# Attention scores on two 64-row groups of the array, maximum and exp matmuls alternating

**Trace summary.** How to read it: one execution, slowest core, us unless ns; L and a number is a source line. 1 busy time by engine, 2 the same in 40 slices (tenths; PEclk the granted TensorE clock), 3 DMA queues, 4 the chain that set the end, 5 groups by cost and what they waited for, 6 DMA issues and landing times.

```text
span 704.6 us, 20385 instructions
## 1 busy us (share of the span) xinstructions
PE 616.9 (88%) x5816; PEld 395.2 (56%) x5817; DVE 498.5 (71%) x1432; ACT 409.2 (58%) x974; POOL 437.4 (62%) x923
## 2 busy tenths in 40 slices
PE   3599999999999999899999999999999993499992
PEld 1355555655555655555555555555555542499992
DVE  3457776676777777887788878787887845277773
ACT  2055655555556555566666666666666671377772
POOL 7055666556566677735576777777775575177774
PEclk9999999999999999999999999999999996599997
DMA  4565664444444443444344434443333301433320
GB/s 120 104 151 149 169 155 108 102 111 93 93 107 98 96 95 94 93 95 101 86 94 101 102 100 100 100 98 98 97 87 87 68 27 44 139 88 89 88 73 12
DMA packets 76985, 68.89 MB, mean 98 GB/s; under 512 B 10916, under 2 KB 67895, under 8 KB 76928
## 3 DMA queue, kind: packets, MB, share of 16 engines
q1 hardware_dynamic: 68016, 56.55, 34.7%
q0 software_dynamic: 2960, 6.91, 2.7%
q10 hardware_dynamic: 5952, 4.73, 2.3%
HBM read 44.34 MB, written 22.69 MB: 95 GB/s over the span
## 4 chain that ended last, share of the span: by engine, by line
PE 65%; issue 7%; ACT 7%; POOL 6%; DVE 5%; DMA 5%; SPq 2%; ACTq 1%; DVEq 0%; POOLq 0%
PE ps_acc L546 14%; PE ps_exp L516 10%; PE ps_max L479 8%; PE ps_x L597 4%; PE ps_max L740 4%; ACT probs L778 3%; PE ps_acc L752 3%; PE ps_acc L607 3%; DMA qk_ops<-zero_rows 3%; PE ps_mv L570 2%; PE ps_acc L621 2%; PE ps_mv L752 2%; PE ps_max L490 2%; PE ps_exp L740 2%; PE ps_max L492 2%
## 5 line engine op out<-in xcount | busy, mean ns | idle before, releaser
L945 DVE TENSOR_REDUCE negmax<-ps_max 128x2 f32<-128x512 f32 (+1 forms) x448 | 304.5, 686 | 128.6 <-PE ps_max L479 49.4
L778 ACT ACTIVATE probs<-ps_exp 128x512 f32<-128x512 f32 x448 | 263.5, 597 | 161.6 <-PE ps_exp L516 161.2
L516 PE MATMUL ps_exp<-qk_ops 128*128 128x256 bf16 (+1 forms) x1024 | 172.3, 261 | 1.2 <-ACT probs L778 0.6
L479 PE MATMUL ps_max<-qk_ops 128*128 128x256 bf16 x768 | 148.2, 275 | 16.3 <-DMA qk_ops<-zero_rows 8.0
L546 PE MATMUL ps_acc<-probs,v_aug 128*32 128x256 f32 (+1 forms) x2048 | 150.4, 365 | 10.0 <-POOL probs L1299 7.9
L1299 POOL TENSOR_SCALAR_AFFINE_SELECT probs<-probs 128x256 f32<-128x256 f32 (+1 forms) x192 | 91.8, 487 | 83.5 <-ACT probs L778 83.1
L516 PEld LDWEIGHTS ps_exp<-qk_ops 128*128 128x128 bf16 x1024 | 84.0, 98 | 54.5 <-ACT probs L778 18.9
L479 PEld LDWEIGHTS ps_max<-qk_ops 128*128 128x128 bf16 x768 | 65.6, 99 | 50.5 <-DVE negmax L945 18.4
L546 PEld LDWEIGHTS ps_acc<-probs,v_aug 128*32 128x32 f32 x2048 | 40.4, 108 | 62.3 <-issue 41.6
L1479 POOL DMA_INDIRECT out_dram<-zout,tokens x39 | 39.2, 1006 | 19.7 <-issue 10.5
L597 PE MATMUL ps_x<-xT,w_in 128*128 128x256 f32 x128 | 42.9, 422 | 0.9 <-ACT xT L803 0.9
(11 more groups left out here) (145 smaller groups left out, 1032.6 us busy)
## 6 DMA issues: line engine op xcount, KB each, us to landing
parts_dram<-parts SPq DMA_DIRECT2D x32, 384.0 KB, 4.2
qk_ops<-parts_dram SPq DMA_DIRECT2D x64, 192.0 KB
qk_ops<-parts_dram SPq DMA_DIRECT2D x64, 128.0 KB
trow<-rows_dram SPq DMA_DIRECT2D x39, 130.0 KB, 2.1
qk_ops<-parts_dram SPq DMA_DIRECT2D x64, 64.0 KB
xin<-in_L_attn_x_dram SPq DMA_DIRECT2D x16, 128.0 KB, 2.2
xres<-in_L_attn_x_dram SPq DMA_DIRECT2D x16, 128.0 KB, 2.3
w_all<-in_L_ffn_w_dram ACTq DMA_DIRECT2D x8, 256.0 KB, 2.9
```

The source lines that it names most:

```text
L479: last = nc.tensor.matmul(bank[:, a * S:(a + 1) * S], q_ops[:, r, h, blk * P:(blk + 1) * P], k_ops[:, r, h, :], start=(a == 0), stop=(a == ...
L516: last = nc.tensor.matmul(bank[:, w * nq:(w + 1) * nq], k_ops[:, r, h, kb * P:(kb + 1) * P], q_ops[:, r, h, q0:S], start=(w == 0), stop=(w ...
L778: nc.scalar.activation(probs[:, hf, u], ps_exp[u % 2][:], ACT.Exp, scale=SCALE).then_inc(exp_done, 1)
L945: nc.vector.tensor_reduce(dst, src, AX.X, ALU.max, negate=True).then_inc(max_reduced, 1)
```

**Old kernel.**

- median of 3 executions: 703.64 us (702.32 to 704.71)
- profiled execution, span: 704.6 us
- PE busy: 616.9 us (88%), 5816 matmuls
- PEld busy: 395.2 us (56%)
- DVE busy: 498.5 us (71%)
- ACT busy: 409.2 us (58%)
- POOL busy: 437.4 us (62%)
- chain that ended last, by engine: PE 65%, issue 7%, ACT 7%, POOL 6%, DVE 5%, DMA 5%

**Computes.**

```python
# layer 0, B=16, S=256, D=128, H=16, HD=8
q, k, v = (split_heads(x @ W) for W in (Wq, Wk, Wv))
scores = einsum('bhqd,bhkd->bhqk', q, k) / sqrt(HD)
scores = where(causal, -inf, scores)
x = layernorm(x + einsum('bhqk,bhkd->bhqd', softmax(scores), v) @ Wo + bo)
# layer 1: layernorm, attention without a mask, residual,
# layernorm, gate, one of 8 experts by argmax (128 -> 512 -> 128), residual
x = layernorm(x + ffn(x))
```

**Patch.** The eight heads of a half are laid out as two groups of four, at partitions 0 to 50 and 64 to 114 of the operand tile, so that a score matmul contracts over 48 or 51 rows of one 64-row group. In unit u the maximum matmuls use group u % 2 and the exp matmuls the other, and the two kinds are issued in turn, after both units' waits. The causal mask, an identity matmul over 128 rows before, becomes two matmuls over 64 rows. The zero rows and their DMA are gone, since the maximum pass contracts over 48 rows alone; the operands of a half come by six DMAs instead of three and that one, and the maxima by two instead of one. The four probability-times-value groups are issued as two pairs, at units 5 and 1, and in layer 0 the units hold other blocks of the scores than before. The GpSimd split of the maxima writes the two groups apart. (Constants and tile sizes that follow from this are left out of the diff.)

```diff
                 heads = slice(hf * HH, (hf + 1) * HH)
-                to = 0
-                for n_parts in (3, 2, 1):
...
-                sp.dma_start(qk_ops[PAIR_ROWS:M_ROWS, r, 0].rearrange("s h t -> s (h t)"), zero_rows[:]).then_inc(ops_in[r], 16)
+                for grp in range(G):
+                    heads = slice(hf * HH + grp * HG, hf * HH + (grp + 1) * HG)
+                    to = grp * ROWS_G
+                    for n_parts in (3, 2, 1):
+                        n_rows, apart = n_parts * HD, (2 * TERMS - n_parts) * HD
+                        pair = bass.AP(src.tensor, src[0:1, heads].offset, [[H * S, n_rows], [apart * H * S, 2], [1, HG * S]])
+                        sp.dma_start(qk_ops[to:to + n_rows, r].rearrange("p t h s -> p t (h s)"), pair).then_inc(ops_in[r], 16)
+                        to += n_rows
...
-                sp.dma_start(qk_ops[PAIR_ROWS:M_ROWS, r, 0].rearrange("s h t -> s (h t)"), m_rows[:, hf]).then_inc(m_in[r], 16)
+                for grp in range(G):
+                    to, m0 = grp * ROWS_G + PAIR_ROWS, grp * TERMS * HG * BLK
+                    sp.dma_start(qk_ops[to:to + TERMS, r, 0].rearrange("s h t -> s (h t)"),
+                                 m_rows[m0:m0 + TERMS * HG * BLK, hf]).then_inc(m_in[r], 16)
...
+            def max_parts(l, u):
+                return 2 if l == 1 else (4 if u < 4 else 6)
...
+            def max_matmul(i, par, n, hf, u, a):
+                l, p, grp = layer_of(n + 1), (par + 1) % 2, u % 2
+                r, n_parts = 2 * p + hf, max_parts(l, u)
+                bank = ps_max[u % 2]
+                at, end = grp * ROWS_G, grp * ROWS_G + PAIR_ROWS
...
+                if a < nh:
+                    h = (2 * (u // 2 % 2) if nh == 2 else 0) + a
+                    last = nc.tensor.matmul(bank[:, a * nk:(a + 1) * nk], q_ops[at:end, r, h, blk * P:(blk + 1) * P],
+                                            k_ops[at:end, r, h, 0:nk], start=(a == 0), stop=(a == n_parts - 1),
+                                            skip_group_check=True)
+                else:
+                    lo = a - nh
+                    cols = bank[:].rearrange("p (a s) -> p a s", a=nh)[:, :, nk - P + lo * ROWS_G:nk]
+                    mask = causal_g[at:at + ROWS_G, 0:P - lo * ROWS_G].unsqueeze(1).to_broadcast([ROWS_G, nh, P - lo * ROWS_G])
+                    last = nc.tensor.matmul(cols, shifted_b[at:at + ROWS_G, (1 - lo) * ROWS_G:(1 - lo) * ROWS_G + P], mask,
+                                            start=False, stop=(a == n_parts - 1), skip_group_check=True)
...
+            def exp_matmul(i, par, n, hf, u, w):
+                l, grp = layer_of(n), 1 - u % 2
+                r, nw = 2 * par + hf, exp_parts(l, u)
+                bank = ps_exp[u % 2]
+                at, end = grp * ROWS_G, grp * ROWS_G + M_ROWS
...
+                last = nc.tensor.matmul(bank[:, w * nq:(w + 1) * nq], k_ops[at:end, r, h, kb * P:(kb + 1) * P],
+                                        q_ops[at:end, r, h, q0:S], start=(w == 0), stop=(w == nw - 1),
+                                        skip_group_check=True)
...
             def probs_v(i, par, n, d, hf, g):
-                a, kb = g // 2, g % 2
-                last_unit = (2 * g + 1) if l == 1 else (1, 2, 4, 5)[g]
+                a, kb = (g // 2, g % 2) if l == 1 else (g % 2, g // 2)
+                last_unit = (2 * g + 1) if l == 1 else (1, 3, 5, 5)[g]
...
             def step(i, par, n, hf):
...
-                    if is_job(n + 1) and u < UNITS[layer_of(n + 1)]:
-                        max_unit(i, par, n, hf, u)
+                    scored = is_job(n + 1) and u < UNITS[layer_of(n + 1)]
+                    raised = is_job(n) and u < UNITS[layer_of(n)]
+                    if scored:
+                        max_wait(i, par, n, hf, u)
+                    if raised:
+                        exp_wait(i, par, n, hf, u)
+                    for a in range(6):
+                        if scored and a < max_parts(layer_of(n + 1), u):
+                            max_matmul(i, par, n, hf, u, a)
+                        if raised and a < exp_parts(layer_of(n), u):
+                            exp_matmul(i, par, n, hf, u, a)
                     late = (n, 0) if hf == 1 else (n - 1, 1)
-                    if is_job(late[0]) and u in (0, 1):
...
+                    if is_job(late[0]) and u == 1:
+                        for g in (2, 3):
+                            probs_v(i, par, n, late[0] - n, late[1], g)
                     if is_job(n) and u < UNITS[layer_of(n)]:
-                        exp_unit(i, par, n, hf, u)
-                        early = {3: 0, 5: 1} if layer_of(n) == 0 else {3: 0, 5: 1, 7: 2}
-                        if u in early:
-                            probs_v(i, par, n, 0, hf, early[u])
+                        if u == 5:
+                            for g in (0, 1):
+                                probs_v(i, par, n, 0, hf, g)
```

More of the change, by code:

```diff
@@ L46 @@
 M_ROWS = PAIR_ROWS + TERMS
-LOAD_DMAS = 4
+LOAD_DMAS = 6
+G = 2
+HG = HH // G
+ROWS_G = P // G
 UNITS = (6, 8)
@@ L134, in seq_postln_kernel @@
         ident_b = sb("ident_b", [P, P], BF16)
-        causal_b = sb("causal_b", [P, P], BF16)
+        causal_g = sb("causal_g", [P, P], BF16)
+        shifted_b = sb("shifted_b", [P, P + ROWS_G], BF16)
         below_b = sb("below_b", [P, P], BF16)
-        ones_b = sb("ones_b", [P, P], BF16)
-        zero_rows = sb("zero_rows", [TERMS, HH * S], BF16)
+        ones_b = sb("ones_b", [P, P + ROWS_G], BF16)
         eps = sb("eps", [P, 1])
@@ L165, in seq_postln_kernel @@
         rest = sb("rest", [P, 2, S])
-        qk_ops = sb("qk_ops", [P, 4, 2, HH, S], BF16)
+        qk_ops = sb("qk_ops", [P, 4, 2, HG, S], BF16)
         q_ops, k_ops = qk_ops[:, :, 0], qk_ops[:, :, 1]
@@ L169, in seq_postln_kernel @@
         negmax = sb("negmax", [P, 2, HH, BLK])
-        m_rest = sb("m_rest", [P, HH * BLK])
-        m_parts = sb("m_parts", [P, TERMS, HH * BLK], BF16)
+        m_rest = sb("m_rest", [P, G, HG * BLK])
+        m_parts = sb("m_parts", [P, G, TERMS, HG * BLK], BF16)
         m_rows = sb("m_rows", [TERMS * HH * BLK, 2, P], BF16)
@@ L330, in seq_postln_kernel @@
         N_CONSTS = 6 + 2 + 2 + 3 + 2 + 2
-        CONST_STEPS = 19
+        CONST_STEPS = 22
         IDENT_STEPS = 3
@@ L391, in load_ops @@
                 else:
[L392 removed]
                     hold(sp, consts_ready, CONST_STEPS)
[L395 to L405 removed]
+                src = parts_dram[p].rearrange("s d h t -> (s d) h t")
+                for grp in range(G):
[6 more added lines that the diff above has]
+                        to += n_rows
             def load_max(i, par, n, d, hf):
@@ L463, in _, with max_wait @@
         def _(pe):
-            def max_unit(i, par, n, hf, u):
+            def max_parts(l, u):
+                return 2 if l == 1 else (4 if u < 4 else 6)
+            def max_wait(i, par, n, hf, u):
                 k, p = n + 1, (par + 1) % 2
@@ L474, in max_unit @@
                     pe.wait_ge(max_reduced, done - 1)
-                if l == 1 or u < 4:
[L476 to L486, removed]
-                else:
[L488 to L493, removed]
-                                            skip_group_check=True)
@@ L495, in max_unit @@
-                last.then_inc(max_scored, 1)
-            def exp_unit(i, par, n, hf, u):
+            def max_matmul(i, par, n, hf, u, a):
[3 more added lines that the diff above has]
+                at, end = grp * ROWS_G, grp * ROWS_G + PAIR_ROWS
+                if l == 1 or u < 4:
+                    blk, nh, nk = (u // 4 if l == 1 else 1), 2, S
+                else:
+                    blk, nh, nk = 0, 4, P
+                if a < nh:
+                    h = (2 * (u // 2 % 2) if nh == 2 else 0) + a
+                    last = nc.tensor.matmul(bank[:, a * nk:(a + 1) * nk], q_ops[at:end, r, h, blk * P:(blk + 1) * P],
+                                            k_ops[at:end, r, h, 0:nk], start=(a == 0), stop=(a == n_parts - 1),
+                                            skip_group_check=True)
+                else:
[4 more added lines that the diff above has]
+                                            start=False, stop=(a == n_parts - 1), skip_group_check=True)
+                if a == n_parts - 1:
+                    last.then_inc(max_scored, 1)
@@ L499, in exp_unit, with exp_wait @@
+            def exp_wait(i, par, n, hf, u):
                 l = layer_of(n)
@@ L501, in exp_unit, with exp_parts @@
                 done = unit_base(2 * i + par, l) + hf * UNITS[l] + u
-                bank = ps_exp[u % 2]
                 if u == 0:
-                    pe.wait_ge(m_in[r], 16 * (i + 1))
+                    pe.wait_ge(m_in[r], 16 * G * (i + 1))
                 if not (n == 0 and hf == 0 and u < 2):
                     pe.wait_ge(exp_done, done - 1)
+            def exp_parts(l, u):
+                return 2 if l == 1 or u < 4 else 4
```

(59 more changed lines are left out.)

6 lines of the change are left out of this document (removed).

**After the run.** New time over old: 1.064, so slower.

The changed kernel took 750.24 us (median of 4 executions, 745.31 to 762.11) beside 703.80 us before: a ratio of 1.064, interval 1.0596 to 1.0684. It is slower by 46 us, where 38 us less was forecast. (Medians are over all executions; ratios leave out those that were disturbed, so a ratio can differ a little from the quotient of the medians.)

A forecast was written before the change was run, and what follows sets the result against it. TensorE was taken to bound both layers; of 94 us possible savings (56, 28 and 10), less shape changes, VectorE's limit and load waits, about 28 us in layer 1 and 10 in layer 0 remained: 666 us, 8 in 10 between 638 and 700.

The forecast's parts named there:

- matmuls on different row groups might overlap: Layer 1 score units: streaming for 512 columns instead of 1,024 saves at most 56 us over 16 units in 16 slots.
- the maximum side alone sets the time of a layer 0 half: Layer 0 score matmuls: 6,144 columns a half remain of 8,192, saving 0.88 us a half, 28 us over 32 halves.
- VectorE's busy share, 0.80 of its time: Layer 1: VectorE keeps its work, so the layer cannot shrink below 0.80 of its time.
- 28 us of gain there and 10 in layer 0: Savings taken after costs and bounds: about 28 us in layer 1 and 10 us in layer 0.
- changes of array shape: Some ten full-array blocks a slot between score units: an estimated 0.1 us each way, costing 60 us at worst.
- Pairs of value groups: Probability-times-value groups issued in pairs: four entries of 0.09 us saved a slot, some 10 us.
- SyncE's two loads of maxima: Before a half's exp matmuls: two loads instead of one of 0.73 us, with waits expected in layer 0.
- The way in which it might end slower: Groups do not overlap: layer 0 streams 14 us more, shape changes add cost, about 725 us; chance of slower 0.12.
- the rivals: Outcomes other than faster (0.82): the same 0.06, slower 0.12, the strongest way to slower being groups that do not overlap.

**Why the prediction was wrong.**

**The main cause is TensorE's clock.** The changed kernel ran at 2.4 GHz for only part of its two layers: a mean granted clock of 0.85 between 100 and 560 us, 138 us at 1.2 GHz, where the kernel before stayed at 1.00. Two mends that leave the overlap, the loads and the pairs in place (row groups widened by rows of zeros, and filler matmuls in layer 0's one long wait) brought the clock to 0.97 and took away 42 of the 46 us: 708.65 us beside 704.71 us before.

**Fewer rows of the array in use brought the clock down, and that is shown. That TensorE's waits did so as well is likely, but not separated from rows.** The kernel before contracted its scores over 128 rows, 77 of them zeros on the query side. With just these 77 rows left out it took 1152.04 us instead of 702.71, at half clock through both layers although TensorE hardly ever stood still (0.9 us of waits from 60 to 1000 us). In the changed kernel 48 and 51 rows are in use at a time when the two kinds overlap; with 61 and 64 (the added rows all zeros) it took 724.35 us instead of 750.24. And 128-row fillers put into TensorE's waits, with the rows left at 48 and 51, gave 724.85 us; with the wider rows, fillers in layer 0's one long wait took that layer's clock from 0.87 to 1.00. Each of the changed kernel's 18 falls between 100 and 560 us came shortly behind a wait of 0.9 us or more. But the fillers end a wait by work on all 128 rows, so they do not say which of the two counts. The Trainium skill ("TensorE: Matmul & The Clock Gate", What's actually happening) says that the gate is set "based on how busy the PE has been recently". The waits agree with that. The kernel with 51 rows, busy 200.00 of 200 us at half clock, does not, if busy means the time that matmuls run; the measurement decides.

**Step by step.**

- The forecast said that matmuls on different row groups might overlap. They do: two pairs of 256 columns within 0.12 us. Right.
- It said that afterwards the maximum side alone sets the time of a layer 0 half, at 0.22 us for 512 columns, and took the same rate for layer 1. This is the step that failed: it priced every column at the clock of the kernel before, and read the rows of zeros as free to drop. The clock is not in the sum at all. The runs showed 138 us at half clock in its place, and two matmuls of 256 columns at 0.40 us instead of 0.22 in the kernel before with its rows of zeros left out.
- It bounded layer 1 by VectorE's busy share, 0.80 of its time, and inside that bound took 28 us of gain there and 10 in layer 0. The first is mis-sized: with the groups widened, the layer 1 slots that stayed at full clock took 17.8 to 18.1 us, against 18.1 to 18.3 before. 0.3 us times 16 slots is 5 us. In layer 0, with fillers in the waits, thirteen slots at full clock took 15.8 us on average against 16.5 for the same slots before, some 11 us in 16 slots, as forecast. Both together are 16 us, where 38 was forecast.
- It put changes of array shape at 0.1 us each way around some ten full-array blocks a slot, 60 us at worst. About right in size: at full clock the block of two transpositions costs 0.08 us more on the way in and 0.15 us more on the way out than before the change. At ten blocks in each of 32 slots, and this block's 0.23 us for each, that is an estimated 74 us of TensorE time, so these changes took most of what the overlap saved there. No run took them out alone.
- Pairs of value groups were to save 10 us. At full clock a pair of layer 1 takes 1.00 us after an entry of 0.09 us; two single groups took 2 x (0.57 + 0.09) = 1.32 us. That is 0.23 us a pair, 15 us of TensorE time for the 64 pairs of that layer, more than forecast, but time that TensorE then spent waiting. Undoing most of the pairs made the kernel slower still, 787.69 us.
- SyncE's two loads of maxima were to cost waits in layer 0. They cost TensorE 1.1 us in all in the changed kernel, and 7.4 us with both mends.
- The way in which it might end slower was to be that the groups fail to overlap. They did overlap, and it ended slower because of the clock, which was not among the rivals.

**Where the expected gain went.** With the clock mended TensorE had some 30 us less to do from 100 to 560 us (402.99 us busy against 432.14), fillers counted, and the time did not move. The timeline of the changed kernel at the end of a layer 1 slot shows where it is lost (bracket: idle time before, and what ended it):

```profile
337.12 0.84 ACT L841 ACTIVATE parts<-ps_x,bqk 128x256 bf16<-128x256 f32 x2 [1.00 <-PE ps_x L615]
...
337.44 0.69 DVE L968 TENSOR_REDUCE negmax<-ps_max 128x2 f32<-128x512 f32 x1 [0.56 <-PE ps_max L495]
...
338.05 0.87 DVE L981 SCALAR_TENSOR_TENSOR rest<-ps_x,bqk,parts 128x256 f32<-128x256 f32 x2
...
338.60 0.27 PE L495 MATMUL ps_max<-qk_ops 48*128 48x256 bf16 x1 [0.96 <-ACT probs L801]
...
338.84 1.28 DVE L968 TENSOR_REDUCE negmax<-ps_max 128x2 f32<-128x512 f32 x2
338.95 0.63 ACT L849 ACTIVATE parts<-rest 128x512 bf16<-128x512 f32 x1 [0.50 <-DVE rest L981]
339.49 1.07 ACT L801 ACTIVATE probs<-ps_exp 128x512 f32<-128x512 f32 x2
...
340.21 0.27 PE L495 MATMUL ps_max<-qk_ops 48*128 48x256 bf16 x1 [1.22 <-DVE negmax L968]
```

ScalarE takes the new query and key products (0.84 us), VectorE takes the rest (0.87 us) before two reductions (1.28 us), ScalarE takes another part (0.63 us) before two exponentials (1.07 us), each engine in its own order. TensorE waits 0.96 us for exponentials and then 1.22 us for a reduction, since it has filled both banks of either kind and the next unit needs one of each. Before the change TensorE needed more time for the score matmuls ahead of this place, and a value group of 0.57 us followed unit 7. That this chain sets the pace is read from the trace; no run here shortened it.

What stays open: why issuing the value groups singly lowers the clock further, and how the loss divides between rows and waits, since wider rows alone gave back 26 us, fillers in the waits of both layers 25 us, and wider rows with fillers in layer 0 only 42 us.

**What to carry to other kernels.**

Before narrowing a contraction, note what the clock is and what runs on the whole array: dropping rows of zeros added up to 64% to the time here. If matmuls must be narrow, try to widen them with rows of zeros to the full group, which added no column here and gave back 26 us, and look at the clock row before anything else when a busy TensorE gets slower. And when a change shortens the busiest engine, walk the timeline of a single slot to the next engine's chain: VectorE's busy share of 0.80 seemed to leave room for 28 us where the chain left 5. Count, too, what each change of array shape costs: here about 0.23 us a block.

**What the runs showed of the hardware.**

- Two kernels with the same columns, order and data differed by a factor of 1.64 in time because one contracted over 51 rows and the other over 128 with 77 rows of zeros: 0.40 us instead of 0.22 us for two matmuls of 256 columns, with 0.9 us of waits from 60 to 1000 us.
- The rows that hold up the clock may be zeros on one side of the product: 13 such rows a group raised the mean clock of layer 1 from 0.86 to 0.97 (0.94 in a second kernel with the same layer 1).
- Score matmuls on two row groups of 48 and 51 rows started 0.00 to 0.01 us apart. A full-array block of two transpositions between them cost 0.08 us on the way in and 0.15 us on the way out.
- The granted clock of a profile is a record of changes. Where none was recorded (before 1057 us in the kernel before with 51 rows) it showed 1.00 at half speed; the step between like matmuls is the check.
